# Choosing the routed tokens inside the first layer's last iterations and inside the experts, with the experts' work cut into half units

**Trace summary.** One profiled execution on the slowest core, in us unless ns is written; L12 is line 12 of the kernel. 1 busy time (PEld: TensorE's weight loads), 2 busy tenths in 40 slices (PEclk: granted clock), 3 DMA queues, 4 the chain that ended last, 5 costly groups with the idle time before them and its releaser, 6 DMA issues. The chain is left out here.

```text
span 1966.6 us, 22843 instructions
## 1 busy us (share of the span) xinstructions
PE 1678.3 (85%) x8588; PEld 1121.4 (57%) x8588; DVE 992.2 (50%) x2206; ACT 545.7 (28%) x1180; POOL 760.8 (39%) x948
## 2 busy tenths in 40 slices
PE   4368898998999898896279999999967999999997
PEld 2245656666665666574236766666654555565564
DVE  3438798989898988784711111101113333444422
ACT  3242525253534435222221111111102222222121
POOL 1656667675757575812034423333221110111100
PEclk9679899898989999878589999999988999999999
DMA  3010111111111111101323322333120000000000
GB/s 106 17 22 17 23 49 23 44 27 28 44 28 44 28 34 28 33 12 32 129 86 86 86 47 56 81 79 82 22 50 4 3 20 22 22 22 22 11 0 22
DMA packets 108318, 77.99 MB, mean 40 GB/s; under 512 B 57384, under 2 KB 101424, under 8 KB 108208
## 3 DMA queue, kind: packets, MB, share of 16 engines
q1 hardware_dynamic: 95920, 59.74, 10.6%
q0 software_dynamic: 12288, 16.79, 4.9%
HBM read 51.34 MB, written 25.17 MB: 39 GB/s over the span
## 5 line engine op out<-in xcount | busy, mean ns | idle before, releaser
L383 DVE SCALAR_TENSOR_TENSOR a_firT<-a_v_ch,a_fir_lw,a_firT 128x511 f32<-128x511 f32 (+14 forms) x480 | 341.8, 777 | 0.0
L1530 DVE TENSOR_SCALAR ex_y<-ps,gT 128x256 f32<-128x256 f32 x64 | 31.0, 484 | 409.1 <-PE ps L1485 409.1
L1485 PE MATMUL ps<-ex_w,ex_hT 128*128 128x256 f32 x1024 | 223.5, 379 | 0.0
L1474 PE MATMUL ps<-ex_xT,ex_w 128*128 128x512 f32 x512 | 222.1, 594 | 0.0
L1440 POOL DMA_INDIRECT acc_dram<-ex_y,idxT x64 | 100.0, 1563 | 293.8 <-DVE ex_y L1530 293.8
L1485 PEld LDWEIGHTS ps<-ex_w,ex_hT 128*128 128x128 f32 x1024 | 194.0, 190 | 29.5 <-issue 3.8
L1512 ACT ACTIVATE ex_hT<-ps 128x512 f32<-128x512 f32 x128 | 76.6, 598 | 368.1 <-PE ps L1474 368.1
L1474 PEld LDWEIGHTS ps<-ex_xT,ex_w 128*128 128x128 f32 x512 | 97.7, 191 | 119.6 <-issue 119.2
L693 POOL TENSOR_TENSOR a_prod<-a_Yp,a_spare 128x126 f32<-128x126 f32 (+22 forms) x248 | 152.9, 616 | 26.4 <-DMA a_Yp<-y_dram 6.9
L1087 PE MATMUL ps<-a_firT,a_w_f 128*128 128x512 f32 x256 | 133.2, 645 | 18.7 <-DVE a_firT L383 18.7
L695 POOL TENSOR_TENSOR a_spare<-a_spare,a_prod 128x126 f32<-128x126 f32 (+22 forms) x248 | 133.0, 536 | 19.4
(11 more groups left out here) (275 smaller groups left out, 2947.1 us busy)
## 6 DMA issues: line engine op xcount, KB each, us to landing
ex_w<-in_L_ffn_w SPq DMA_DIRECT2D x16, 1024.0 KB, 8.6
a_xa<-in_L_attn_hidden_states SPq DMA_DIRECT2D x8, 512.0 KB, 4.0
a_xr<-in_L_attn_hidden_states SPq DMA_DIRECT2D x8, 512.0 KB, 4.6
a_Yp<-y_dram SPq DMA_DIRECT2D x16, 256.0 KB, 3.7
acc_dram<-a_xr SPq DMA_DIRECT2D x8, 512.0 KB, 4.3
xn_dram<-a_gxn SPq DMA_DIRECT2D x8, 512.0 KB, 3.2
l_xw<-acc_dram SPq DMA_DIRECT2D x8, 512.0 KB, 3.9
out<-l_xw SPq DMA_DIRECT2D x8, 512.0 KB, 2.9
```

What stands on the lines that cost most here:

```text
L383: nc.vector.scalar_tensor_tensor(out[:, kind, c, s:], v, w[:, c, n - 1 - s:n - s], out[:, kind, c, s:], ALU.mult, ALU.add).then_inc(fir_st ...
L1474: ins = nc.tensor.matmul(ps[:, n % 4, :], w1[j][:, c, f * P:(f + 1) * P], xT[j][:, c, half * 512:(half + 1) * 512], start=c == 0, stop=c = ...
L1485: ins = nc.tensor.matmul(dn_slot(n), hT[half][:, f, (n % 4) * CAP:(n % 4 + 1) * CAP], w2[j][:, f, :], start=f == 0, stop=f == FB - 1)
```

**Starting point.**

| what | value |
|---|---|
| median of 3 runs | 1981.21 us (1975.06 to 1982.22) |
| the profiled execution | 1968.41 us, its span 1966.6 us |
| mean granted TensorE clock | 0.918 of full speed |
| busy: PE, DVE, ACT, POOL | 1678.3, 992.2, 545.7, 760.8 us |
| instructions | 22843 |

**Reference program.**

```python
scores = jnp.einsum('ntd,ed->nte', x, gate_w)            # n = 8 sequences, t = 512, e = 8
probs = jax.nn.softmax(scores, axis=-1)
g, m = jax.lax.top_k(probs.transpose(0, 2, 1), k)        # k = 128 tokens per (sequence, expert)
xin = x[batch_idx, m]
h = jnp.einsum('nekd,edf->nekf', xin, w1)                # f = 1024
h = jax.nn.gelu(h, approximate=False)
h = jnp.einsum('nekf,efd->nekd', h, w2)
out_tok = g[..., None] * h
out = jnp.zeros((n, t, d), dtype=x.dtype).at[batch_idx, m].add(out_tok)
```

**Patch.** The choice is taken apart into steps (class `Choice`) and done in two halves: sequences 0 to 3 inside `attention0`, whose probabilities are there by its last two iterations, and sequences 4 to 7 inside `experts`. `choose_tokens` is gone. A half has 32 rows of 512; they are laid out as 64 rows of 256 (the two halves of the tokens), each gets its 128 largest in 16 rounds, and a merge picks the 128 largest of the two sorted lists: PE turns the second list round with a mirrored unit matrix (`flip`, a new constant, which SP loads), and DVE takes element by element the larger one.

```diff
+class Choice:
+    def pe_rows(self):
+        for t in range(NT):
+            lo = t // 2 * R
+            ins = nc.tensor.matmul(self.rows[lo:lo + R, (t % 2) * P:(t % 2 + 1) * P], self.prob[:, t, self.half * R:(self.half + 1) * R],
+                                   self.const[:, C_EYE:C_EYE + P], start=True, stop=True)
+    def pe_back(self, pe):
+        pe.wait_ge(self.moved, 1)
+        nc.tensor.transpose(self.back[:, 0:2 * R], self.vals, self.const[0:2 * R, C_EYE:C_EYE + 2 * R])
+        nc.tensor.transpose(self.back[:, 2 * R:4 * R], self.idxf, self.const[0:2 * R, C_EYE:C_EYE + 2 * R]).then_inc(self.back_ps, 1)
+    def pe_turn(self, pe):
+        pe.wait_ge(self.ranked_ready, 1)
+        pe.wait_ge(self.flip_in, 16)
+        for k in range(2):
+            nc.tensor.matmul(self.turned[:, 2 * k * R:(2 * k + 1) * R], self.const[:, C_EYE:C_EYE + P], self.ranked[:, k, 0:R], start=True, stop=True)
+            ins = nc.tensor.matmul(self.turned[:, (2 * k + 1) * R:(2 * k + 2) * R], self.flip, self.ranked[:, k, R:2 * R], start=True, stop=True)
+        ins.then_inc(self.turned_ps, 1)
+    def dve_rounds(self, dve, count):
+        for r in range(self.n, self.n + count):
+            nc.vector.max(v, self.work).then_inc(self.found, 1)
+            nc.vector.max_index(self.idx[:, 8 * r:8 * r + 8], v, self.work).then_inc(self.found, 1)
+            nc.vector.match_replace(self.work, v, self.work, -1.0).then_inc(self.found, 1)
+    def dve_merge(self, dve):
...
```

In `attention0` (DVE, then PE); `e` = `B - 2` is sequence 6 in the ninth iteration, `e` = `B - 1` sequence 7 in the tenth:

```diff
@@ DVE join, behind mix(e, 1)
+                if e == B - 2:
+                    choice.dve_take(dve)
+                if e == B - 1:
+                    choice.dve_rounds(dve, 1)
@@ DVE main, ahead of route_scores(e)
+                if e == B - 2:
+                    choice.dve_rounds(dve, 9)
+                if e == B - 1:
+                    choice.dve_rounds(dve, 4)
+                    choice.dve_moved(dve)
+                    choice.dve_ranked(dve)
                 if e is not None:
                     route_scores(e)
+                if e == B - 1:
+                    choice.dve_merge(dve)
@@ PE join, behind f_of(e, 1)
+                if e == B - 2:
+                    pe.wait_ge(prob_done, HALF_ROWS // E)
+                    pe.wait_ge(hid_ready, e * 4 + 4)
+                    choice.pe_rows()
@@ PE main
+                if e == B - 1:
+                    choice.pe_back(pe)
                 if e is not None:
                     route_scores(e)
+                if e == B - 1:
+                    choice.pe_turn(pe)
```

In `experts` a unit is now an expert with one half of the sequences, and the first two units are those of sequences 0 to 3 of experts 0 and 1. The int32 weights of the last FFN are turned here (`raw_T`, six times six transposes on PE; the casts and copies on ACT). SP loads everything in this block:

```diff
+UNITS = [(0, 0), (1, 0), (0, 1), (1, 1)] + [(e, half) for e in range(2, E) for half in range(2)]
@@ SP
+            load(0)
+            load(1)
+            sp.dma_start(flip[:], A["const"][:, C_FLIP:C_FLIP + P]).then_inc(choice.flip_in, 16)
...
+            for e in range(2, E):
+                sp.wait_ge(dn_ps, 4 * max(at[e - 2, 0], at[e - 2, 1]) + 4)
+                load(e)
@@ POOL
             gather(0)
             gather(1)
+            scatter(0)
+            gather(2)
+            scatter(1)
+            gather(3)
+            for i in range(2, last):
+                if i + 2 < last:
+                    gather(i + 2)
+                scatter(i)
@@ PE
+            choice.pe_rows()
+            transposes(0)
+            transposes(1)
+            up(0)
+            up(1)
+            pe.wait_ge(xT_ready, 4)
+            choice.pe_back(pe)
+            down(0)
+            choice.pe_turn(pe)
+            down(1)
+            transposes(2)
+            up(2)
+            transposes(3)
+            up(3)
+            for i in range(2, last):
+                if i + 2 < last:
+                    transposes(i + 2)
+                down(i)
+                if i < 8:
+                    raw_T(i - 2, i + 2)
+                if i + 2 < last:
+                    up(i + 2)
@@ DVE
+            choice.dve_take(dve)
+            take(0)
+            take(1)
+            choice.dve_rounds(dve, CAP // 8)
+            choice.dve_moved(dve)
+            choice.dve_ranked(dve)
+            weighted(0)
+            choice.dve_merge(dve)
+            weighted(1)
+            take(2)
+            take(3)
```

More of the change, by code:

```diff
@@ L30 @@
 C_ROW0 = C_MHALF + 32
-C_END = C_ROW0 + B * E
+C_FLIP = C_ROW0 + B * E
+C_END = C_FLIP + P
 def constant_table():
@@ L1386, in experts @@
-def experts(nc, A, const, ps, first, xn_dram, acc_dram, idxT, gT):
+UNITS = [(0, 0), (1, 0), (0, 1), (1, 1)] + [(e, half) for e in range(2, E) for half in range(2)]
+def experts(nc, A, const, ps, weights, prob, xn_dram, acc_dram, idxT, gT):
     FB = F0 // P
+    HB = F1 // P
+    at = {u: i for i, u in enumerate(UNITS)}
+    last = len(UNITS)
     with ExitStack() as ctx:
@@ L1392, in experts @@
         eye = const[:, C_EYE:C_EYE + P]
-        w1 = [first[0], sb("w1_1", [P, DB, F0])]
-        w2 = [first[1], sb("w2_1", [P, FB, D])]
-        hT = [sb(f"hT{half}", [P, FB, 512]) for half in range(2)]
+        w1 = [sb(f"w1_{j}", [P, DB, F0]) for j in range(2)]
+        w2 = [sb(f"w2_{j}", [P, FB, D]) for j in range(2)]
+        hT = [sb(f"hT{j}", [P, FB, 512]) for j in range(2)]
         xg = [sb(f"xg{j}", [P, B, D]) for j in range(2)]
@@ L1432, in gather, with scatter @@
                                             bass.IndirectOffsetOnAxis(idxT[:, r:r + 1], 0)).then_inc(got[n], 16)
-            def scatter(e):
-                for n in range(B):
-                    pool.wait_ge(y_ready, e * B + n + 1)
+            def scatter(i):
+                e = UNITS[i][0]
+                for k, n in enumerate(sequences(i)):
+                    pool.wait_ge(y_ready, 4 * i + k + 1)
                     if e:
@@ L1444, in _ @@
             gather(1)
-            for e in range(E):
-                scatter(e)
-                if e + 2 < E:
-                    gather(e + 2)
+            scatter(0)
[6 more added lines that the diff above has]
+                scatter(i)
             for n in range(B):
@@ L1453, in _, with transposes @@
         def _(pe):
-            def transposes(e, half):
-                for c in range(DB):
-                    u = 2 * half + c
-                    if e * 4 + u >= 2:
-                        pe.wait_ge(xT_ready, e * 4 + u - 1)
-                    for k in range(4):
-                        n = 4 * half + k
+            def transposes(i):
+                e = UNITS[i][0]
+                if 5 <= i < 11:
+                    pe.wait_ge(raw_done, 2 * (i - 4))
+                if i == 2:
+                    pe.wait_ge(choice.merged, CHOSEN)
+                for c in range(DB):
+                    u = 2 * i + c
+                    if u >= 2:
+                        pe.wait_ge(xT_ready, u - 1)
+                    for k, n in enumerate(sequences(i)):
                         if c == 0:
@@ L1476, in up, with down @@
                     ins.then_inc(up_ps, 1)
[L1478 to L1483 removed]
+            def down(i):
+                e = UNITS[i][0]
+                pe.wait_ge(up_ready, (i + 1) * FB)
+                if i == 0:
+                    pe.wait_ge(choice.taken, 1)
+                for k in range(4):
+                    n = 4 * i + k
+                    if n >= 2:
+                        pe.wait_ge(y_ready, n - 1)
@@ L1514, in _, with take @@
+            for i in range(last):
+                gelu(i)
+                if i == 2:
+                    act.wait_ge(raw_in, 48)
+                    for n in range(3):
+                        nc.scalar.activation(rawf[n][:], raw[n][:], ACT.Copy, scale=1.0 / 127.0).then_inc(raw_ready, 1)
+                if 3 <= i < 9:
+                    raw_out(i - 3)
         @block.vector
         def _(dve):
-            def take(e, half):
+            def take(i):
+                e, half = UNITS[i]
```

295 lines of the change are left out of this document (147 added, 148 removed).

**Forecast.** Experts bound by TensorE, the gain lying in the hole ahead of them: first product 31.2 us earlier, experts +15.3, total -15.9 off the median of 1981.2, so 1965 us, range 1950 to 1984.

**Effect.**

| | kernel before | changed kernel |
|---|---|---|
| median, four runs each, taken together | 1978.35 us (1975.06 to 1982.22) | 1956.05 us (1954.03 to 1957.09) |
| the profiled execution | 1968.41, its span 1966.6 | 1957.09, its span 1954.9 |
| granted TensorE clock | 0.918 | 0.923 |
| busy: PE, DVE, POOL | 1678.3, 992.2, 760.8 | 1678.0, 1007.2, 761.8 us |

What follows compares the result with a forecast made beforehand.

Steps and rivals of the forecast that it cites:

- A: Hole before the experts: gathers wait for the copies in front, first product at 36, total 1984 us; chance 0.10.
- B: Rounds in attention and experts: they do not shrink, staying at 2.29 us, +18.4, total 1984 us; chance 0.08.
- D: Experts from unit 4 on: TensorE's clock does not come back, up to 2051 us; chance 0.07.
- C: Experts: no wait for weights, they come in time, -10.4, total 1955 us; chance 0.05.
- A round, 1.46 us: DVE: a round on 256 columns takes 1.46 us against 2.29, each of three passes losing 0.28 us.
- Rounds at no cost: Last two attention iterations: nine rounds and three single ones fit into DVE's waits and cost nothing.
- End of the attention, +5.4: Tail of the attention: four last rounds delay the router's products by 2.9 us, turn and merge add 2.5.
- the term of `pe_turn`: End of the attention: eight PE passes at 0.24 us each, 1.9 us behind the router's products.
- First product 17.4 behind SP: Hole before the experts: first product 17.4 us behind SP's start, bounds 13.7 and 36, same eight gathers ahead.
- Queue or share of the engines: Gathers beside SP's copies: by the round robin rule alone, first product at 13.7 and the sum 3.7 us lower.
- The wait for weights, +9.4 and +1.0: Experts, `up` of unit 4: one PE wait for expert 2's weights, +9.4 us, and +1.0 coming back at low clock.
- Transposes and raw transposes, -2.7 and +3.9: Experts on PE: reordered transposes without waits save 2.7 us; transposes of int32 weights, no longer hidden, cost 3.9.

Runs made afterwards that it cites:

- second profiles: Both kernels run again without edit: the kernel before 1975.69 us, ratio 0.9982; the changed kernel 1962.67 us, ratio 0.9927.
- Experiment 2: Changed kernel with all 16 rounds of sequences 0 to 3 at the end of the attention: 1981.75 us, ratio to the kernel before 1.0027.
- experiment 4: Changed kernel with gathers of even and odd experts on semaphores of their own: 1955.76 us, ratio to the kernel before 0.9892.
- experiment 6: Changed kernel with expert 1's weights and later loads asked for only after units 0 and 1 are transposed: 1957.08 us, ratio to the kernel before 0.9914.
- experiment 8: Changed kernel with weights by halves, gathers apart, loads late and rounds early together: 1940.42 us, ratio to the kernel before 0.9821.
- Experiment 3: Changed kernel with a semaphore for each half of the weights, the first half asked for earlier: 1951.82 us, ratio to the kernel before 0.9863.
- experiment 1: The kernel before, run again without edit for a second profile: 1975.69 us against 1976.80, ratio 0.9982.

**Why the prediction was right.**

Faster was right, and so were the difference and the mechanism: forecast -15.9 us by the steps, measured -15.4 and -16.3 between marks (first profiles, second profiles), and -15.7 between the medians of all runs. That the sum is right within half a us is in part luck: single terms are off by up to 2.3 us, and their errors cancel (end of the attention -1.1, first product +1.8, clock behind the wait +1.6, transposes -2.3, raw transposes -0.6). Rivals A, B and D fall: a first product 36 us behind SP (19.2), rounds of 2.29 us (1.49), a clock that stays down (1.00 between 1105 and 1448.8 us, two waits of 0.95 besides the one). C falls too, the wait is there. By the steps:

- **A round, 1.46 us.** Right: nine rounds lie between 894.94 and 908.22, 1.48 each. That it shrinks by the same 0.28 a pass as another operation does held within 0.02.
- **Rounds at no cost.** Right for the nine and for the three single ones: even behind the third DVE still waits 0.24 us for PE (in the second profile nothing is left of that wait). The sums there come 0.5 later than before (934.26 is 4.33 behind its like in the earlier trace rows, the mark 3.82), but it is PE's products ahead of them that are late, at a lower clock; in the second profile of the kernel before, without any round there, the same row is 0.3 later (944.15, by marks 13.92 apart). Experiment 2 shows it for all twelve.
- **End of the attention, +5.4.** It was 4.3 and 4.9. PE's router products start 946.98 - 939.83 - 3.82 = 3.3 later by the mark of that profile, 2.9 forecast. From their end to the last probabilities it is 953.35 - 950.49 = 2.9, forecast 4.1: the term of `pe_turn`, eight passes at 0.24 or 1.9 us, was mis-sized. All eight lie between 950.32 and 951.30, partly beside the router's last products and copy, at a clock of 1.00. The 0.24 came from passes over 128 columns at a clock of 0.50; in the second profile, where the clock is still 0.50, the eight take 1.75 (954.48 to 956.23) and the stretch 3.6.
- **First product 17.4 behind SP.** It was 19.2. The landing of 6.5 was right (5.6 to 6.8). The step that failed here is "the same eight are still ahead of it": these are now of two experts, and a gather of expert 1 waits on POOL for the landing of the same sequence's gather of expert 0 (1.94, and 3.0 in three waits, where 0.30 each is there without a wait too). Without it, 17.0 (experiment 4). I had read the order of the gathers and not their waits.
- **Queue or share of the engines.** The Trainium skill (DMA: Bandwidth & Descriptors, section on queues, rings and completion order) has the engine go round robin between queues, by which I had worked out 13.7 as the other end. Measured, a gather beside SP's copies takes twice as long (6.3 against 2.7 at the fastest of experiment 6) but does not wait for them: the first one, issued at 955.55, lands 6.7 us later, ahead of three 1 MB copies of which one was asked for before it (issued at 955.20, 955.72 and 956.33, landed 8.4, 11.2 and 15.1 us later). What the rule says of whole copies agrees. The 13.7 comes back only when all but 2 MB of the loads go and the gathers no longer wait for each other (experiment 8); the later loads alone give 15.3 (experiment 6).
- **The wait for weights, +9.4 and +1.0.** The wait was right, in place and size: from the raw transposes at 1078.46 to `up` at 1088.18 it is 9.7 us. The clock behind it was mis-sized: 16.58 - 14.00 = 2.6 us, in the second profile 2.0. Experiment 3 takes away both, 11.4 to 12.6. It changes two things at once, the semaphores and the time at which the first half is asked for; by the landings in the changed kernel (5.2 and 9.0) an estimate is that a semaphore for each half would by itself have left about 4 us less to wait; that was not tried.
- **Transposes and raw transposes, -2.7 and +3.9.** Both mis-sized, in the same sense: -2.3 and -0.6 on the total, which the clock behind the wait (+1.6) makes up for in part. I took a row's length as its price; but a group of eight lasts 1.04 in its row, and the next instruction starts 0.88 behind it (1104.59, 1105.47), since ends are modelled and overlap. By starts: 14 groups of 0.88 are 12.3, against 17.3 before, -5.0; five raw groups at 0.66 (1081.72, 1082.38) are +3.3; the two uncovered copies 2 x (1.98 - 0.88) = +2.2 (the forecast's own terms for them, 2.2 in place of 1.04, make +2.3, not +2.4). With the 9.7 and 2.6 above and 1.1 for the back transposes and the turn that makes +13.9, in the second profile (10.1 and 2.0) +13.7. Measured were +15.1 and +13.7; of the first, 0.7 is the first pair of `up` at a lower clock, 29.32 against 28.66.
- **The number, 1965.** I added the difference to the median of three runs, 1981.2. Of 55 runs it is 1976.5, so the base was 4.7 too high; that is half of the 9 us to 1956.05. The rest is only argued. If all four runs of the first measurement had the profiled one's 1062.5 us behind the mark (1957.09 - 894.60), their mark stood at 891.5 to 894.6, early in the spread of all profiles from 890.8 to 904.7. But three of the four have no profile, and the changed kernel's second profile has 1065.3 behind the mark, with 3.2 more in the last layer; so how the rest divides between the mark and that layer stays open.

What sets whether an iteration of the attention takes 102.4 or 105.4 us was not tried. That PE's small waits shift the moment at which the clock goes down fits the rows of experiment 1, and is only argued.

**What to carry to other kernels.**

Work that is moved into waits costs only what does not fit into them: list the waits with their lengths, fill each only to its end, and put nothing in the last chain. When two stages come closer together, look what each buffer's next load waits for: a semaphore for each half of the weights, with the first half asked for as soon as its buffer is free, gave back 12 of the 15 us that the experts had lost, and one for the gathers of each expert 2 us of the hole. And where the times spread by more than the effect, measure from a mark behind the unchanged part: between marks the two kernels' profiles agree with themselves within 0.6 us, while their runs spread over 19 and 23.

**What was not expected of the hardware.**

- The same iteration of the attention, with the same 653 passes, takes mostly about 102.4 or about 105.4 us from run to run, at a granted clock of 0.92 or 0.90 in the two that are shown. At the mark, ten profiles lie up to 14 us apart.
- After 8.9 us without work TensorE ran at 1.2 GHz for about 5 us of its next 32 passes (2.6 lost); in the first ten us of the experts the mean clock lies between 0.75 and 0.92 in the ten profiles, for the same products.
- The issue of a 64 KB copy behind four of 1 MB took 6.27 us on SP (6.46 in the second profile), that of the first four 0.37 to 0.68; right behind only two of 1 MB, in experiment 6, it took 0.58. Why was not tried.

```profile
957.05 6.27 SPq L1471 DMA_DIRECT2D ex_flip<-in_const  x1
```
